# Self-attention of a decoder layer: products laid out per head, the trip of the result through DRAM taken out, scores one slot ahead

## The chip, the cores and the metric

The kernel runs on one core of a Trainium2 chip. The metric is the device time of one execution in microseconds. An execution that is profiled gives the trace; three more, without a profile, give the time to compare with.

## What is computed

The reference is a decoder layer on 64 sequences of 64 tokens with 128 features: self-attention, cross-attention and a mixture of experts, each behind a layer norm and added to x. The change touches self-attention alone, with 16 query heads in 4 groups of 4 heads (GROUPS = 4), each group with a key and a value of its own, and 8 features a head:

```python
x = x + _L0_attn_ref(_layernorm(x, axis=-1), L0_attn_Wq, L0_attn_Wk, L0_attn_Wv, L0_attn_Wo)
...
q = (x @ Wq).reshape(b, s, H, HD).transpose(0, 2, 1, 3)
k = (x @ Wk).reshape(b, s, KV, HD).transpose(0, 2, 1, 3)
v = (x @ Wv).reshape(b, s, KV, HD).transpose(0, 2, 1, 3)
k = jnp.repeat(k, GROUPS, axis=1)
v = jnp.repeat(v, GROUPS, axis=1)
attn = jnp.einsum('bhqd,bhkd->bhqk', q, k) * scale
attn = attn + slopes[None, :, None, None] * rel[None, None, :, :]
attn = jax.nn.softmax(attn, axis=-1)
out = jnp.einsum('bhqk,bhkd->bhqd', attn, v)
out = out.transpose(0, 2, 1, 3).reshape(b, s, H * HD)
return out @ Wo
```

## The kernel before

The program has stages one after another, with all engines meeting between two of them: self-attention, cross-attention with the routing, the experts, and the sum of their results. In `self_attention` the 64 sequences (batches) are taken four at a time: 16 **steps** of 4 batches, or 256 tokens. Each engine runs its own program (`pipeline` writes out the first and last steps and loops over the others, two a turn), and the engines meet only at semaphores (`wait`). On PE, ACT and DVE a step s is four **slots** (b = 0 to 3), one for each batch n = 4s + b; in a slot an engine also does pieces of work for the step before or for steps to come. An engine does its instructions in the order of the code: what stands behind an instruction that waits, waits too.

The work of one step, in the order in which the data goes:

- DVE takes mean and variance of the step's rows of x, POOL the root, DVE the normed xn; PE turns xn over into ps_t (L544), ACT copies it out twice, as xT and as its high part xT_hi (L332, L333), and DVE makes the low part xT_lo (L435). PE projects to q and k with six products (L509 to L511, into ps_proj), and v with eight small ones (L535), which ACT places in v_bd (L328). This runs two to three steps ahead.
- ACT rounds q and k to their high parts (`high_parts`, L299 and L300), DVE makes the low parts (`low_parts`, L396). SP's queue writes the parts to scratch in DRAM with eight transfers a step (L231; called the **part writes** here), and when these have landed, and the buffer's last user is done, loads them back in another layout as q_st and k_st with two (L219; the **place loads**). k_dram must have been filled with zeros once before (L208).
- For each batch PE makes the scores (L494, into ps_s, two banks), DVE their maxima for each query (L403, into z), PE turns these over (L502), ACT copies them into rows of q_st (L315), and PE makes the scores again, transposed and with the maxima taken off (L561, into the one bank ps_st). ACT takes Exp of that into probs (L309).
- One step later PE multiplies probs with the values and with ones, for the sums (L523: 8 + 8 instructions of 256 columns, four of them side by side in four strips of 32 columns of the array, one for each batch; each fp32 product shows as two records). DVE takes the reciprocals in two halves (L443) and multiplies (L447) into att.
- att lies with the batch on the partitions' strips and the head on the free axis; the output projection wants the head on the partitions. So SP writes att to scratch in DRAM (four transfers, L238), waits until they have landed, and loads attT (L241). PE multiplies it with wo (L553), and DVE adds the result to x (L423).

At the stage's end DVE, ACT and PE fold weights for the next stage (`fold_weights`), with the last residual sum behind it on DVE.

The lines that the trip consists of, on SP:

```python
for b in range(STEP):
    sp.dma_start(by_batch[1 - par][:, :, b, :], att[32 * b:32 * b + 32, 1 - par, :, :])\
      .then_inc(s_out[1 - par], 16)
wait(sp, s_out[1 - par], STEP * moved(s - 1, 1 - par))
sp.dma_start(attT[:, 1 - par, :], by_head[1 - par]).then_inc(s_move[1 - par], 16)
```

Of the kernel before, what the change touches and what calls it, by code (L numbers as in the profile page):

```python
# [11 lines left out]
P = 128  # L12
# [31 lines left out]
def live(i, n):  # L44

    return not isinstance(i, int) or 0 <= i < n
# [54 lines left out]
def self_attention(nc, x_sb, x_dram, x_loaded, later, w, sem, sb, pb):  # L101
# [30 lines left out]
    recip, att = f32("sa_recip", HG * SEQ), f32("sa_att", 2, HG, SEQ)  # L132
    attT = f32("sa_attT", 2, TOK)
# [4 lines left out]
    ps_z, ps_st = pb("ps_z"), pb("ps_st")  # L138
    ps_pv = [pb("ps_pv0"), pb("ps_pv1")]
# [11 lines left out]
    s_ST, s_exp, s_PV = sem("sa_scoresT"), sem("sa_exp_done"), sem("sa_pv_product")  # L151
    s_rec, s_att = sem("sa_reciprocal"), sem("sa_normalised")
    s_move = [sem("sa_att_moved_even"), sem("sa_att_moved_odd")]
    s_out = [sem("sa_att_out_even"), sem("sa_att_out_odd")]
    moved = lambda s, par: 8 * (s - par) + 16

    by_batch, by_head = [], []
    for n in ("even", "odd"):
        scratch = nc.dram_tensor(f"sa_scratch_{n}", (HG, 32, STEP, SEQ), FP32).ap()
        by_batch.append(scratch.rearrange("h r b q -> r h b q"))  # L160
        by_head.append(scratch.rearrange("h r b q -> (h r) (b q)"))
# [20 lines left out]
    LOADS, LATER = 7, 15  # L182

    with nc.Block() as block:

        @block.sync
        def _(sp):
            for dst, src in ((wq_raw[:, :], w["sa_wq"]), (wk_raw[:, :], w["sa_wk"])):
                sp.dma_start(dst, src).then_inc(s_qk, 16)
            for dst, src in ((ident[:, :], w["ident"]), (z[:, :, :, :], w["sa_z"]),  # L190
                             (q_rows[MAX_ROW:P, :], w["sa_q_rows"][MAX_ROW:P, :]),
                             (k_rows[MAX_ROW:P, :], w["sa_k_rows"][MAX_ROW:P, :]), (wv[:, :], w["sa_wv"]),
                             (ones_gd[:, :, :], w["sa_ones"]), (wo[:, :], w["sa_wo"])):
                sp.dma_start(dst, src).then_inc(s_wload, 16)
            rest = slice(TPS * X_PARTS[-1], TILES)
            sp.dma_start(x_sb[:, rest, :], x_dram[:, rest, :]).then_inc(x_loaded[-1], 16)
            for dst, src in ((wqT[:, :, :], w["ca_wqT"]), (wkT[:, :, :], w["ca_wkT"]), (wv_raw[:, :], w["ca_wv"]),
                             (mask_raw[:, :], w["ca_mask"]),
                             (later.wo[:, :, :], w["ca_wo"]), (later.wg[:, :], w["ff_wg"]),
# [1248 lines left out]
```

## Time and profile before

| | |
|---|---|
| median of three runs | 803.67 us (802.56 to 807.14) |
| the profiled execution | 805.75 us, its span 803.9 us |
| PE busy | 635.8 us of the span (79%) |
| DVE busy | 533.4 us (66%) |
| ACT busy | 429.5 us (53%) |
| self-attention | from the start to about 229 us |

Around the span lie 1.9 us that the trace doesn't show. The engines' busy times are sums over stages with different limits, so they say little about a change to one stage; for that the rows below show stretches of self-attention. In the timeline a row gives its start, its length (with x2 and more: of a run of such instructions, from the first start to the last end), engine, line, operation, what it writes and reads, and in brackets how long the engine had been idle before it and what ended that. SPq is SP's queue, where the length is that of issuing. A matmul's length holds some 0.2 us of running empty, beside which the next one already runs; so what a group of matmuls costs is read from its start to the start of the next.

### The profile page before, as it was taken

How to read it: one execution, taken by the hardware profiler on the slowest of the kernel's cores; microseconds unless marked ns; L12 is line 12 of the kernel's file. 1: busy time of each engine (PE TensorE's matmuls, PEld its weight loads, DVE VectorE, ACT ScalarE, POOL GpSimd, SP SyncE). 2: the span in 40 equal slices, each digit the busy share in tenths (PEclk: the TensorE clock that was granted, in tenths of full speed). 3: DMA queues.
4: the chain of work that ended last, by engine and by line, in shares of the span. 5: the costliest groups of instructions: out<-in, count | busy, mean ns of one | idle time of the engine just before them, and what ended most of it. 6: DMA issues, size and time to landing. Idle time of an engine off the chain costs nothing. (4 is left out here: it accounts for less than half of the span.)

```text
span 803.9 us, 24509 instructions
## 1 busy us (share of the span) xinstructions
PE 635.8 (79%) x8579; PEld 553.6 (69%) x8579; DVE 533.4 (66%) x1613; ACT 429.5 (53%) x958; POOL 258.3 (32%) x354
## 2 busy tenths in 40 slices
PE   2187877767749999999999999999751499999930
PEld 1165555545438888888988888888650499999930
DVE  3256656765455777888888889887754367777715
ACT  2155545544326666666666666666420377777720
POOL 2212221221021112333333333332234056767640
PEclk9999999999759999999999999999995699999975
DMA  8656456655124000000000000000004222222109
GB/s 261 171 132 147 106 140 151 150 147 130 31 79 198 9 9 16 19 20 20 20 21 20 20 20 20 14 14 12 12 22 86 48 73 75 74 73 70 52 8 313
DMA packets 81482, 60.36 MB, mean 75 GB/s; under 512 B 47552, under 2 KB 73793, under 8 KB 81168
## 3 DMA queue, kind: packets, MB, share of 16 engines
q1 hardware_dynamic: 70752, 48.10, 22.8%
q0 software_dynamic: 4544, 8.47, 3.4%
q10 hardware_dynamic: 6128, 3.02, 1.4%
q8 instruction: 35, 0.57, 0.3%
q14 instruction: 23, 0.19, 0.1%
HBM read 37.06 MB, written 23.41 MB: 75 GB/s over the span
## 5 line engine op out<-in xcount | busy, mean ns | idle before, releaser
L1168 POOL DMA_INDIRECT results_by_token<-ex_y,ex_dest x78 | 79.1, 1014 | 27.3 <-issue 25.2
L403 DVE TENSOR_REDUCE sa_z<-sa_ps_s 128x8 f32<-128x512 f32 x64 | 44.3, 691 | 62.4 <-PE sa_ps_s L494 60.3
L1279 PE MATMUL ex_o<-ex_w_now,ex_hT 128*128 128x128 f32 x624 | 75.7, 275 | 0.0
L1279 PEld LDWEIGHTS ex_o<-ex_w_now,ex_hT 128*128 128x128 f32 x624 | 72.8, 192 | 0.0
L827 DVE TENSOR_REDUCE ca_neg_max<-ca_st 128x8 f32<-128x512 f32 x64 | 43.3, 676 | 43.8 <-PE ca_st L1043 25.6
L712 POOL DMA_INDIRECT rows_by_expert<-ro_rows,ro_place_u x64 | 63.3, 989 | 22.4 <-issue 21.7
L1081 PE MATMUL ca_m<-ca_wo,ca_oT 128*128 128x128 f32 x512 | 63.8, 279 | 2.1 <-DVE ro_logits L915 2.1
L1192 ACT ACTIVATE ex_hT<-ex_h,ex_b_now 128x256 f32<-128x256 f32 x156 | 61.4, 473 | 4.0 <-PE ex_h L1268 3.5
L1268 PE MATMUL ex_h<-ex_xT_hi,ex_w_now 128*128 128x256 f32 x312 | 62.1, 297 | 1.3 <-DVE ex_xT_lo L1240 1.3
L756 ACT COPY ca_q<-ca_p 128x512 f32<-128x512 f32 x64 | 37.6, 588 | 47.6 <-PE ca_p L982 47.5
L1081 PEld LDWEIGHTS ca_m<-ca_wo,ca_oT 128*128 128x128 f32 x512 | 61.1, 195 | 2.4 <-issue 2.4
L778 ACT COPY ca_v<-ca_p 128x512 f32<-128x512 f32 x64 | 37.3, 584 | 39.5 <-PE ca_p L991 39.3
L309 ACT ACTIVATE sa_probs<-sa_ps_st 128x512 f32<-128x512 f32 x64 | 38.5, 601 | 30.0 <-PE sa_ps_st L561 29.4
L494 PE MATMUL sa_ps_s<-sa_k_st,sa_q_st 128*128 128x256 f32 x128 | 30.3, 322 | 28.3 <-DMA sa_k_st<-sa_k_scratch 28.1
L814 DVE TENSOR_REDUCE ca_sums<-ca_raised 128x8 f32<-128x512 f32 x64 | 43.5, 679 | 10.5 <-ACT ca_raised L772 9.9
L1268 PEld LDWEIGHTS ex_h<-ex_xT_hi,ex_w_now 128*128 128x128 f32 x312 | 49.2, 195 | 1.8 <-DVE ex_w_now L1237 1.7
L747 ACT COPY ca_oT<-ca_o 128x512 f32<-128x512 f32 x64 | 34.4, 589 | 29.2 <-PE ca_o L1023 28.6
L1012 PE MATMUL ca_pt<-ident,ca_probs 128*128 128x128 f32 x256 | 41.2, 275 | 10.0 <-DVE ro_place L891 6.4
L819 DVE TENSOR_TENSOR ca_probs<-ca_raised,ca_recip 128x512 f32<-128x512 f32 x64 | 45.8, 715 | 2.9
L830 DVE TENSOR_TENSOR ca_low<-ca_st,ca_neg_max 128x512 f32<-128x512 f32 x64 | 44.3, 692 | 2.2
L1012 PEld LDWEIGHTS ca_pt<-ident,ca_probs 128*128 128x128 f32 x256 | 31.3, 140 | 20.3 <-DVE ro_place L891 7.2
L1023 PE MATMUL ca_o<-ca_pT,ca_v 64*64 64x64 f32 x2048 | 44.8, 226 | 0.0
(198 smaller groups left out, 1812.8 us busy)
## 6 DMA issues: line engine op xcount, KB each, us to landing
sa_q_scratch<-sa_q_parts SPq DMA_DIRECT2D x64, 96.0 KB
sa_q_st<-sa_q_scratch SPq DMA_DIRECT2D x16, 384.0 KB, 3.8
sa_k_st<-sa_k_scratch SPq DMA_DIRECT2D x16, 384.0 KB, 4.6
ex_rows<-rows_by_expert SPq DMA_DIRECT2D x39, 130.0 KB, 2.3
w<-in_ff_w SPq DMA_DIRECT2D x2, 2048.0 KB, 10.1
co_both<-results_by_token SPq DMA_DIRECT2D x8, 512.0 KB, 7.8
ca_keys<-in_ctxT SPq DMA_DIRECT2D x16, 128.0 KB, 2.2
out_x<-x_sb ACTq DMA_DIRECT2D x8, 256.0 KB, 6.5
```

Source lines behind the costliest of these rows:

```text
L403: nc.vector.tensor_reduce(z[:, b % 2, :, MAX_ROW:MAX_ROW + G1], ps_s[b % 2][:, :].rearrange("p (a g k) -> p a g k", a=2, g=G1), axis=AX.X, ...
L712: nc.gpsimd.indirect_dma_start(rows_dram, at, out_rows[:, 1 - par, t, k, :], None)\
L814: nc.vector.tensor_reduce(sums[:, :], raised[:, old, :, :], axis=AX.X, op=ALU.add).then_inc(S["summed"], 1)
L819: tt(probs[:, old, :, :], raised[:, old, :, :], recip[:, :].unsqueeze(2).broadcast_to([P, HALF, SEQ]), ALU.mult)\
L830: tt(low[:, u % 2, :, :], scores, neg_max[:, u % 2, :].unsqueeze(2).broadcast_to([P, HALF, SEQ]), ALU.add)\
L1012: ins = nc.tensor.transpose(ps_pt[:, a * P:(a + 1) * P], probs[:, r, 2 * a:2 * a + 2, :].rearrange("p b k -> p (b k)"), ident[:, :])
L1023: ins = nc.tensor.matmul(ps_o[b][64 * h1:64 * h1 + 64, (2 * a + old) * SEQ:(2 * a + old + 1) * SEQ], v_all[keys_of, owner, tile, HD2 * h:H ...
L1081: ins = nc.tensor.matmul(ps_m[:, 0:P], oT[:, t, c // 2, c % 2, :, :].rearrange("p b q -> p (b q)"), wo[:, c, :], start=(c == 0), stop=(c = ...
L1168: nc.gpsimd.indirect_dma_start(result_dram, at, y[:, q, h, :], None, bounds_check=TOPK * BATCH * SEQ - 1, oob_is_err=False)\
L1192: nc.scalar.activation(hT[:, par, c, :], ps_h[c][:, 0:ROWS], ACT.Gelu_apprx_tanh, bias=b1_now[:, par, c:c + 1]).then_inc(S["gelu"], 1)
L1268: ins = nc.tensor.matmul(ps_h[c][:, 0:ROWS], left, right[:, par, :], start=left is hi and right is xT_hi, stop=right is xT_lo)
L1279: ins = nc.tensor.matmul(ps_o[q][:, h * P:(h + 1) * P], hT[:, q, c, h * P:(h + 1) * P], w2_now[:, (slot - 1) % SLOTS, c, :], start=(c == 0 ...
```

## The change

- **Product per head.** The step's probs are multiplied with 32 + 32 instructions of 64 columns. A strip of the array now belongs to a head of the group, and the batch goes to the free axis, so that att comes out of PSUM with the layout that wo needs. The trip through scratch (L238, L241 of before) and attT are gone. The values are multiplied in slot 1 and the ones (the sums) in slot 2; before, both stood in slot 1.
- **Banks.** ps_pv has one bank in place of two (PE waits for the step before's att, `s_att`, before it writes again); ps_st has two in place of one, so Exp of a batch and the transposed scores of the next don't wait for each other.
- **Scores ahead.** The scores of batch n + 1 stand in slot n (`scores_ahead`), in slot 3 behind the projections and the output projection.
- **Moved.** The projections from slot 0 of the next step to slot 3 (one slot earlier); `high_parts` from slot 1 to slot 0; the placing of v from slot 1 to slot 2; xT_hi is copied ahead of xT; on DVE the reciprocals and att go to slot 3, slot 0 and slot 1 of the step behind, and the residual sum ahead of the statistics.
- **Loads.** Identity joins the first group of loads, and PE begins with that group alone. The zeros of k_dram are issued ahead of the rest of x; the fifteen loads for later stages are issued in steps 0 to 2, five in each, behind the part writes.
- **Fold.** PE's part of the folding is split in two around the last output projection.

```diff
-    ps_z, ps_st = pb("ps_z"), pb("ps_st")
-    ps_pv = [pb("ps_pv0"), pb("ps_pv1")]
+    ps_z, ps_pv = pb("ps_z"), pb("ps_pv")
+    ps_st = [pb("ps_st0"), pb("ps_st1")]
...
             sp.wait_ge(s_zero, 4)
             sp.dma_start(k_dram.rearrange("x r a b g k -> (r a) x (b g k)"), zeros[0:MAX_ROW, :].unsqueeze(1).broadcast_to([MAX_ROW, 2, G1 * TOK]))\
               .then_inc(s_kzero, 16)
+            rest = slice(TPS * X_PARTS[-1], TILES)
+            sp.dma_start(x_sb[:, rest, :], x_dram[:, rest, :]).then_inc(x_loaded[-1], 16)
             sp.wait_ge(s_kzero, 16)
...
-                if live(s - 1, STEPS):
-                    wait(sp, s_att, s)
-
-                    for b in range(STEP):
-                        sp.dma_start(by_batch[1 - par][:, :, b, :], att[32 * b:32 * b + 32, 1 - par, :, :])\
-                          .then_inc(s_out[1 - par], 16)
-                    wait(sp, s_out[1 - par], STEP * moved(s - 1, 1 - par))
-                    sp.dma_start(attT[:, 1 - par, :], by_head[1 - par]).then_inc(s_move[1 - par], 16)
+                if isinstance(s, int) and 0 <= s < 3:
+                    for dst, src in of_later[5 * s:5 * s + 5]:
+                        sp.dma_start(dst, src).then_inc(s_later, 16)
...
-                if b == 1 and live(s + 2, STEPS):
+                if b == 0 and live(s + 2, STEPS):
                     high_parts(s, par)
-                if b == 1 and live(s + 1, STEPS):
+                if b == 2 and live(s + 1, STEPS):
 
                     wait(act, s_V, s + 2)
...
+                if b == 1 and live(s - 2, STEPS):
+                    wait(dve, s_rec, 2 * (s - 1))
+                    nc.vector.tensor_tensor(att[:, par, :], ps_pv[:, 0:256], recip[:, :], ALU.mult).then_inc(s_att, 1)
...
+                maxima()
+                if b == 0:
+                    residual()
+                    reciprocals(1, s - 2)
...
+                if b == 3:
+                    reciprocals(0, s - 1)
...
+            def scores_ahead(s, par, b):
+                n = STEP * s + b
+                if live(n + 1, BATCH):
+                    of, owner, m = (s + 1, 1 - par, 0) if b == 3 else (s, par, b + 1)
+                    wait(pe, s_placed[owner], placed(of, owner))
+                    wait(pe, s_reset, of - 1)
+                    wait(pe, s_max, n)
+                    for a in range(2):
+                        ins = nc.tensor.matmul(ps_s[m % 2][:, a * 256:(a + 1) * 256],
+                                               q_st[:, owner, m, 2 * a:2 * a + 2, :].rearrange("p h q -> p (h q)"),
+                                               k_st[:, owner, m, :, :].rearrange("p g k -> p (g k)"), start=True, stop=True)
+                    ins.then_inc(s_S, 1)
...
-                if b == 1 and live(s - 1, STEPS):
+                if b != 3:
+                    scores_ahead(s, par, b)
+                if b in (1, 2) and live(s - 1, STEPS):
 
                     owner = 1 - par
                     wait(pe, s_exp, STEP * s)
-                    wait(pe, s_att, s - 2)
+                    wait(pe, s_att, s - 1)
                     ones = ones_gd[:, :, :].rearrange("p g c -> p (g c)")
-                    for out in (0, 256):
+                    for m in range(STEP):
+                        cols = slice(256 * (b - 1) + SEQ * m, 256 * (b - 1) + SEQ * m + SEQ)
+                        weights = v_bd[:, owner, m, :] if b == 1 else ones
                         for gp in range(2):
-                            for m in range(STEP):
-                                weights = v_bd[:, owner, m, :] if out == 0 else ones
-                                ins = nc.tensor.matmul(ps_pv[owner][32 * m:32 * m + 32, out:out + 256],
-                                                       weights[:, 32 * gp:32 * gp + 32], probs[:, owner, m, gp, :],
-                                                       start=(gp == 0), stop=(gp == 1), tile_position=(0, 32 * m),
+                            for h in range(HG):
+                                ins = nc.tensor.matmul(ps_pv[32 * h:32 * h + 32, cols], weights[:, 32 * gp:32 * gp + 32],
+                                                       probs[:, owner, m, gp, SEQ * h:SEQ * h + SEQ],
+                                                       start=(gp == 0), stop=(gp == 1), tile_position=(0, 32 * h),
                                                        skip_group_check=True)
-                    ins.then_inc(s_PV, 1)
+                    ins.then_inc(s_v if b == 1 else s_PV, 1)
...
-                    wait(pe, s_exp, n - 1)
+                    wait(pe, s_exp, n - 2)
                     for gp in range(2):
-                        ins = nc.tensor.matmul(ps_st[:, gp * 256:(gp + 1) * 256],
+                        ins = nc.tensor.matmul(ps_st[(b - 1) % 2][:, gp * 256:(gp + 1) * 256],
```

How this moves PE's instructions, in the middle of the loop, from the end of a step (slot 3) to the middle of slot 1 of the next. Names: sa_ps_s the scores, sa_ps_z the turned maxima, sa_ps_proj the projections, sa_ps_st the transposed scores, sa_ps_pv the product with the probs. Before:

```order
L553 MATMUL sa_ps_t<-sa_wo,sa_attT 128x128 x2
L561 MATMUL sa_ps_st<-sa_q_st,sa_k_st 128x256 x2
L52 ISA
L494 MATMUL sa_ps_s<-sa_k_st,sa_q_st 128x256 x2
L502 MATMUL sa_ps_z<-ident,sa_z 128x128 x2
L52 REGISTER_ALU
L509 MATMUL sa_ps_proj<-sa_xT_hi,sa_wq_hi 128x256
L510 MATMUL sa_ps_proj<-sa_xT_hi,sa_wq_lo 128x256
L511 MATMUL sa_ps_proj<-sa_xT_lo,sa_wq_hi 128x256
```

Now:

```order
L498 MATMUL sa_ps_z<-ident,sa_z 128x128 x2
L52 REGISTER_ALU
L539 MATMUL sa_ps_proj<-sa_xT_hi,sa_wq_hi 128x256
L540 MATMUL sa_ps_proj<-sa_xT_hi,sa_wq_lo 128x256
L541 MATMUL sa_ps_proj<-sa_xT_lo,sa_wq_hi 128x256
L539 MATMUL sa_ps_proj<-sa_xT_hi,sa_wk_hi 128x256
L540 MATMUL sa_ps_proj<-sa_xT_hi,sa_wk_lo 128x256
L541 MATMUL sa_ps_proj<-sa_xT_lo,sa_wk_hi 128x256
L551 MATMUL sa_ps_t<-sa_wo,sa_att 128x128 x2
L478 MATMUL sa_ps_s<-sa_k_st,sa_q_st 128x256 x2
L560 MATMUL sa_ps_st<-sa_q_st,sa_k_st 128x256 x2
```

The first scores of the next step (L494, now L478) stood at the head of its slot 0, ahead of the projections; now they stand in slot 3 of the step before, behind projections and output projection.

PE in slots 1 and 2, where the product with the probs stands. Before:

```order
L523 MATMUL sa_ps_pv<-sa_probs,sa_v_bd 32x256 x8
L523 MATMUL sa_ps_pv<-sa_probs,sa_ones 32x256 x8
L535 MATMUL sa_ps_t<-sa_wv,sa_xT 64x32 x8
L561 MATMUL sa_ps_st<-sa_q_st,sa_k_st 128x256 x2
L494 MATMUL sa_ps_s<-sa_k_st,sa_q_st 128x256 x2
```

Now:

```order
L513 MATMUL sa_ps_pv<-sa_probs,sa_v_bd 32x64 x32
L52 REGISTER_ALU x2
L524 MATMUL sa_ps_t<-sa_wv,sa_xT 64x32 x8
L52 REGISTER_ALU
L560 MATMUL sa_ps_st<-sa_q_st,sa_k_st 128x256 x2
L52 REGISTER_ALU
L498 MATMUL sa_ps_z<-ident,sa_z 128x128 x2
L478 MATMUL sa_ps_s<-sa_k_st,sa_q_st 128x256 x2
L513 MATMUL sa_ps_pv<-sa_probs,sa_ones 32x64 x32
```

The two halves of the product, one behind the other before, now have the v product, the transposed scores, the turned maxima and the next scores between them.

SP's queue in the loop, one step. Before (sa_q_scratch and sa_k_scratch are the DRAM scratch of the parts, sa_scratch_even that of att):

```order
L219 DMA sa_q_st<-sa_q_scratch 96x1024
L219 DMA sa_k_st<-sa_k_scratch 96x1024
L52 ISA
L231 DMA sa_q_scratch<-sa_q_parts 384x1x64 x4
L231 DMA sa_k_scratch<-sa_k_parts 96x1x64 x4
L238 DMA sa_scratch_even<-sa_att 32x4x64 x4
L52 ISA
L241 DMA sa_attT<-sa_scratch_even 128x256
```

Now:

```order
L204 DMA sa_q_st<-sa_q_scratch 96x1024
L206 DMA sa_k_st<-sa_k_scratch 96x1024
L52 ISA
L214 DMA sa_q_scratch<-sa_q_parts 384x1x64 x4
L219 DMA sa_k_scratch<-sa_k_parts 96x1x64 x4
```

Five transfers and one wait for a landing are gone from the step; the next place loads follow the part writes directly.

## Rows read from the trace of the kernel before

**Rows 1.** Stretches: length; busy us of PE, PEld, DVE, ACT, POOL; clock; DMA; GB/s.

```profile
0.00:25.00 25.00, 5.65 (x32) 4.23 (x32) 9.58 (x34) 7.04 (x13) 9.10 (x16) 1.00 0.93 277
...
100.00:125.00 25.00, 18.27 (x175) 13.19 (x175) 16.39 (x38) 12.87 (x31) 5.57 (x6) 0.93 0.66 164
...
150.00:175.00 25.00, 18.94 (x216) 13.99 (x209) 17.46 (x40) 13.76 (x34) 8.10 (x8) 1.00 0.53 127
```

**Rows 2.** Timeline of one step, SP's queue and PE: start us, length us, what.

```profile
103.90 0.52 PE L494 MATMUL sa_ps_s<-sa_k_st,sa_q_st 128*128 128x256 f32 x2 [2.78 <-DMA sa_k_st<-sa_k_scratch]
...
105.35 1.88 SPq L238 DMA_DIRECT2D sa_scratch_even<-sa_att  x4
...
109.26 0.32 SPq L219 DMA_DIRECT2D sa_q_st<-sa_q_scratch  x1
```

**Rows 3.** Timeline of the head, SP's queue: two place loads.

```profile
33.00 0.33 SPq L219 DMA_DIRECT2D sa_q_st<-sa_q_scratch  x1
...
41.53 0.31 SPq L219 DMA_DIRECT2D sa_q_st<-sa_q_scratch  x1
```

**Rows 4.** Timeline of the stage: its marks, from first scores to last residual.

```profile
38.19 0.77 PE L494 MATMUL sa_ps_s<-sa_k_st,sa_q_st 128*128 128x256 f32 x2 [12.15 <-DMA sa_k_st<-sa_k_scratch]
...
202.50 0.80 PE L494 MATMUL sa_ps_s<-sa_k_st,sa_q_st 128*128 128x256 f32 x2 [2.72 <-DMA sa_k_st<-sa_k_scratch]
...
213.89 0.60 ACT L309 ACTIVATE sa_probs<-sa_ps_st 128x512 f32<-128x512 f32 x1 [0.59 <-PE sa_ps_st L561]
...
228.62 0.42 DVE L423 TENSOR_TENSOR x_sb<-sa_ps_t,x_sb 128x256 f32<-128x256 f32 x1
```

**Rows 5.** Timeline of the head, SP's queue: loads, zeros, first part write.

```profile
7.93 4.67 SPq L205 DMA_DIRECT2D ca_wqT<-in_ca_wqT  x1
...
19.52 0.43 SPq L208 DMA_DIRECT2D sa_k_scratch<-sa_zeros  x1
...
25.70 2.69 SPq L231 DMA_DIRECT2D sa_q_scratch<-sa_q_parts  x4
```

**Rows 6.** Timeline of a step without a stall: links of the chain.

```profile
113.34 0.69 PE L553 MATMUL sa_ps_t<-sa_wo,sa_attT 128*128 128x128 f32 x4
...
113.63 0.42 DVE L435 TENSOR_TENSOR sa_xT_lo<-sa_xT,sa_xT_hi 128x256 fp32r<-128x256 f32 x1
...
114.85 0.37 PE L509 MATMUL sa_ps_proj<-sa_xT_hi,sa_wq_hi 128*128 128x256 f32 x1
...
115.72 0.50 PE L561 MATMUL sa_ps_st<-sa_q_st,sa_k_st 128*128 128x256 f32 x2
...
116.91 1.07 PE L523 MATMUL sa_ps_pv<-sa_probs,sa_v_bd 128*32 128x256 f32 x16 [0.23 <-ACT sa_probs L309]
...
117.27 0.59 ACT L299 CAST sa_q_parts<-sa_ps_proj 128x512 fp32r<-128x512 f32 x1
...
117.75 0.57 ACT L300 CAST sa_k_parts<-sa_ps_proj 32x512 fp32r<-32x512 f32 x1
...
118.77 0.66 PE L535 MATMUL sa_ps_t<-sa_wv,sa_xT 128*64 128x32 f32 x16
...
119.36 0.50 PE L561 MATMUL sa_ps_st<-sa_q_st,sa_k_st 128*128 128x256 f32 x2
...
119.48 0.44 ACT L328 COPY sa_v_bd<-sa_ps_t 64x64 f32<-64x64 f32 x2 [1.16 <-PE sa_ps_t L535]
...
119.94 0.60 ACT L309 ACTIVATE sa_probs<-sa_ps_st 128x512 f32<-128x512 f32 x1
...
120.56 0.36 ACT L315 CAST sa_q_st<-sa_ps_z 32x256 fp32r<-32x256 f32 x1
...
121.40 0.44 PE L544 MATMUL sa_ps_t<-ident,sa_xn 128*128 128x128 f32 x2 [1.08 <-DVE sa_xn L428]
...
121.88 0.37 ACT L332 COPY sa_xT<-sa_ps_t 128x256 f32<-128x256 f32 x1 [0.95 <-PE sa_ps_t L544]
```

**Rows 7.** Timeline of cross-attention, PE: its small products.

```profile
300.01 0.70 PE L1023 MATMUL ca_o<-ca_pT,ca_v 64*64 64x64 f32 x32
```

More of the change, by code:

```diff
@@ L337, in body @@
                     slot(s, par, b)
[L338 to L339 removed]
+                    if isinstance(s, int) and s == -2 and b == 0:
+                        constant_rows()
             pipeline(act, -3, STEPS + 1, body, 3, 4)
@@ L405, in maxima, with residual, reciprocals @@
                                                 axis=AX.X, op=ALU.max, negate=True).then_inc(s_max, 1)
-                maxima()
+                def residual():
+                    if live(s - 3, STEPS):
+                        wait(dve, s_Wo, s - 2)
+                        rows = x_sb[:, bass.ds(TPS * (s - 3), TPS), :]
+                        nc.vector.tensor_tensor(rows, ps_t[:, 0:TOK].rearrange("p (t n) -> p t n", t=TPS), rows, ALU.add)\
+                          .then_inc(s_res, 1)
+                def reciprocals(half, step):
+                    if live(step, STEPS):
+                        wait(dve, s_PV, step + 1)
+                        if half == 0:
+                            wait(dve, s_att, step)
+                        cols = slice(P * half, P * half + P)
+                        nc.vector.reciprocal(recip[:, cols], ps_pv[:, 256:512][:, cols]).then_inc(s_rec, 1)
+                if b == 1 and live(s - 2, STEPS):
+                    wait(dve, s_rec, 2 * (s - 1))
+                    nc.vector.tensor_tensor(att[:, par, :], ps_pv[:, 0:256], recip[:, :], ALU.mult).then_inc(s_att, 1)
+                if b == 3 and live(s + 3, STEPS):
+                    wait(dve, s_xThi, s + 4)
+                    wait(dve, s_xTf, s + 4)
+                    nc.vector.tensor_tensor(xT_lo[:, 1 - par, :], xT[:, 1 - par, :], xT_hi[:, 1 - par, :].bitcast(FP32),
+                                            ALU.subtract).then_inc(s_xTlo, 1)
+                maxima()
+                if b == 0:
+                    residual()
+                    reciprocals(1, s - 2)
+                if b == 0 and live(s + 3, STEPS):
+                    if isinstance(s, int) and s + 3 in X_PARTS:
+                        dve.wait_ge(x_loaded[X_PARTS.index(s + 3)], 16)
+                    for t in range(TPS):
+                        ins = nc.vector.bn_stats(stats[:, 1 - par, t, :], x_sb[:, bass.ds(TPS * (s + 3) + t, 1), :].rearrange("p a n -> p (a n)"))
+                    ins.then_inc(s_stats, 1)
                 if b == 1 and live(s + 3, STEPS):
@@ L463, in _, with fold_weights @@
         def _(pe):
-            pe.wait_ge(s_wload, 16 * LOADS)
-            def fold_weights():
-                pe.wait_ge(s_later, 16 * LATER)
-                pe.wait_ge(s_max, BATCH)
-                for c in range(4):
+            pe.wait_ge(s_qk, 48)
+            def fold_weights(part):
+                if part == 0:
+                    pe.wait_ge(s_later, 16 * LATER)
+                    pe.wait_ge(s_max, BATCH)
+                for c in (0, 1) if part == 0 else (2, 3):
                     wait(pe, s_scaled, c - 1)
@@ L541, in slot @@
                     wait(pe, s_xTf, s + 3)
-                    wait(pe, s_xThi, s + 3)
                     for t in range(TPS):
```

172 lines of the change are left out of this document (64 added, 108 removed).

## Prediction

> **What bounds the kernel now.** Only self-attention changes, so I read first where it starts and ends. Its first scores start at 38.19 us; the last step's first scores at 202.50; the last Exp ends at 213.89 + 0.60 = 214.5; the last residual sum ends at 229.0 [rows 4]. So: a head of 38.2 us, fifteen step periods in 164.3 us (10.95 us each), a drain of 12.0 and a tail of 14.5. The windows show no full engine in the steps: in 150 to 175 us PE is busy for 18.9 of 25, DVE 17.5, ACT 13.8, the DMA engines 0.53 of the time. In the first 25 us the DMA engines are: 0.93 [rows 1]. The head is thus bound by transfers, the steps by something that is full by another measure.
>
> The timeline of one step tells which. SP's queue issues, behind its eight part writes, four att writes from 105.35, and the next place loads only at 109.26. From 105.35 to 109.26, 3.9 us, SP serves only the trip of att through DRAM, issuing or waiting for the first half to land. The place loads come late for it: PE stood still for 2.78 us until k_st had landed at 103.90 [rows 2]. The same queue before the trip exists, in the head: place loads at 33.00 and at 41.53, 8.53 us apart, with the eight writes and their landing in between [rows 3]. So SP's cycle is 8.5 us without the trip and above 10 with it, and 8.5 + 3.9 is more than a step because the writes' landing hides in the trip.
>
> **What the change does, part by part.**
>
> *The trip removed.* SP's cycle falls to 8.5 us. Place loads land 5.2 us after their issue (33.00 to 38.19 [rows 3, 4]). For a step whose first scores start at 0, the loads of the next one are released by a transposed product done at about 2.3, and by the landing of writes whose issue starts at about 4.6 of the step before, so about 2 in this one: they land at 7.5. SP would then allow 8.5 to 9.
>
> *The order on PE.* The next limit is the chain through PE, ACT and DVE. I walk it with durations of rows 6; time 0 is the first scores of a step, now the second last work of slot 3. The transposed scores behind them start at 0.23, and Exp follows 0.58 later (119.36 to 119.94), at 0.8; it takes 0.60, the copy of the rows 0.36, so 1.75. PE's next transposed scores wait for this, until 1.8. ACT now has the high parts here (moved from slot 1 to slot 0): 0.48 + 0.57 (117.27, 117.75), until 2.9. That pushes the Exp of the step's last batch from 2.4 to 2.9; it ends at 3.5 and releases the values product. That takes 1.1 (below), until 4.65; the v product 0.59 (118.77 to 119.36), until 5.25; transposed scores, then 0.58, Exp 0.60, rows 0.36, the two copies of v 0.44: 7.2. On PE itself the same point (two transposes, scores, the sums product) is reached at 7.25. Then the turning of xn; ACT takes it 0.48 later (121.40 to 121.88), two copies of 0.37 in 0.64, DVE's low half 0.42, together until 8.9. The six projections take 0.87 (114.85 to 115.72) less some 0.1 of waiting, the output projection 0.69 less its 0.25 of draining, so 10.1: the next step's first scores. **A full step takes 10.1 us**, and the place loads, there at 7.5, have 2.6 to spare. DVE works for 17.5 of 25 us in 40 instructions [rows 1], 0.44 each. The values product also waits for att of two steps before, because one bank ps_pv has taken the place of two. DVE reaches it after the maxima (from 0.45), the residual, a reciprocal and two statistics: six times 0.44 later, at 3.1, when PE waits for Exp until 3.55 anyway. That is a new wait with 0.5 us of cover; what is late beyond it costs PE as much in every step, and everything queued behind the product on PE (v, transposed scores, the sums) with it.
>
> *Many small products.* A step's product was 8 + 8 instructions of 256 columns, each shown as two records; now 32 + 32 of 64 columns. The two blocks took 118.77 - 116.91 = 1.86 [rows 6]. No row has 32-column weights with 64 moving columns. The nearest are two: ca_o (64x64, 64 columns) has 32 records in 0.70 us, and with the last one's own 0.22 taken off, 0.48 for 31 steps, 15 ns a record [rows 7]; the v product (64-column weights) has 16 in 0.66, less 0.22, 29 ns [rows 6]. I take 15: ca_o also runs four side by side, and has the same 64 columns. So 64 x 15 = 0.95, with the change to whole weights 1.1 a block, 2.2 a step: 0.35 more than before, already in the walk. The other bound is 1.9 a block.
>
> *A rule that speaks against it.* The Trainium skill, "TensorE: Matmul & The Clock Gate", section "Wait — 56ns, not 53.3ns?", says that matmuls never start less than about 25 ns apart, however small. An estimate by this page: a block would take 64 x 25 = 1.6 us, a step 1.3 more, sixteen steps 20 us more, 794 in place of 774. This case's trace does not agree: ca_o starts its records 15 ns apart [rows 7], where several tiles of the array run side by side.
>
> *Scores ahead, two banks for transposed scores.* They cost nothing by themselves (the same instructions) and take the chain scores, maxima, turning out of a slot; their worth is in the walk. While the place loads are late nothing is won by them; when they are early, the stall of 2.78 goes, and with it the lower clock behind it (granted 0.93 in 100 to 125, 1.00 in 150 to 175 [rows 1]).
>
> *Head.* The zeros that k_dram needs are issued at 19.52, behind fifteen loads for later stages, and let the first part writes go at 25.70 [rows 5]. Now they stand behind the stage's own weights alone: by the shapes 1.25 MB, 0.38 MB of x from ACT's queue and 0.77 MB of zeros, 2.4 MB, 8.7 us at 277 GB/s [rows 1]; with some 3 us until the first transfer runs they have landed by about 12. The rest of x (1.7 MB, 6.1 us) is queued behind them. Writes that follow it may be held, as the wqT load behind x was for 4.67 us at 7.93 [rows 5]; I take them as held until half of x has gone, 14.6. From the first write to the first place load took 33.00 - 25.70 = 7.3 [rows 3, 5], the landing 5.2: first scores at 27 (25 if not held), 11.2 earlier. The first step's own projections are ready before that, since PE no longer waits for the last of the stage's weights. The fifteen loads come back in steps 0 to 2; the five of step 0 are 2.27 MB, 8 us of DMA ahead of step 2's place loads. Of that 2.6 lies in their slack and more in the shorter step 1 before it.
>
> *Drain and tail.* Scores ahead shorten the drain: by the same walk, 10.5 for 12.0. The tail is the folding of the weights, a chain between ACT and DVE that starts behind the last att; the two blocks take as long at the lower clock, a residual sum stands between the reciprocals: 0.6 more. The trip of the last att was hidden behind this folding, so its removal gains nothing there.
>
> **Sum.** Head -11.2. Periods: the first 8.5 (SP's cycle [rows 3], no product yet), the second 11.2 (late loads), eleven of 10.1, then 8.2 and 7.5 (no turning and projecting for a step to come): 146.5 for 164.3, so -17.8. Drain -1.5, tail +0.6. Together -29.9 from the profiled execution's 805.75: 775.8. The median of the three runs is 2.1 below that execution, so 773.8 beside it: **774 us**.
>
> **Rivals.**
> 1. The compute chain was the floor of a step all along, and the trip hidden: warm steps of before already had place loads only just in time. Periods would stay at some 10.7 for eleven steps, 6.5 more: 781; with the early steps too slow as well, head and drain alone are gained: 791. For it: PE, DVE and ACT were nearly as busy as in my walk. Against it: 2.78 us of standing still in a step [rows 2].
> 2. My walk has too many links in a row; SP's cycle bounds: periods of 9, 1.1 less in eleven steps: 762. For it: rows 3. Against: each link waits for a semaphore that the code names.
> 3. The small products run between the paces of the two rows, at 22 ns: 7 ns more for 2,048 records, 14 us: 788. For it: four streams of all 128 rows each, where ca_o has two of 64. Against it: before, such streams ran side by side with no loss (32 records of 256 columns in 1.86 [rows 6]). An estimate by that page of the Trainium skill is the 794 above.
> 4. Not faster: the small products run at the pace of the v product or worse. Each ns a record costs 128 x 16 = 2,048 ns; at 29 ns that is 29 us, and all gain is gone: 803. Above some 30 ns a record it is slower. For it: the v product has full 128 rows, as these have. Against it: its weights have twice the columns of these, and ca_o, with 64 columns and four tiles, runs at 15.
>
> **How the numbers follow.** Forecast 0.57; rival 1 0.16 ; rival 2 0.12; rival 3 0.06; rival 4 0.09 (half of it within 0.5%, half slower). A measurement of this kernel tells some 0.5% (4 us) from no change. Faster: 0.91; same 0.04; slower 0.05. The range takes in the forecast, rivals 1 and 2 (0.85 together): 761 to 792. The forecast's own range, from the hold in the head (2) and 0.3 us a step, is 769 to 779.
>
> **What would show it.** First scores at 25 to 27 us; from step 3 on, 10.1 us between the first scores of steps, with no wait of PE for k_st above 0.3; values and sums blocks of 1.0 to 1.2 us each, at 14 to 16 ns a record; SP waiting for PE and DVE, not for scratch; ACT's Exp behind the high parts; stage end near 199 us. I am wrong if the small products' pace is above 20 ns, if PE waits for att (DVE late by more than 0.5), if the place loads still end a wait each step, or if the granted clock falls in the steps.

## The result, and the profile after

The changed kernel takes 795.44 us (median of 7 runs, 793.30 to 799.62) beside 804.90 for the kernel before (802.42 to 809.09): a ratio of 0.9887, 95% interval 0.9853 to 0.9920. The forecast was 774, in a range of 761 to 792. The direction is right; 9 us were gained instead of some 30, and the time lies outside the range.

The marks of the stage after, from the timeline; they answer to [rows 4]:

```profile
26.55 1.22 PE L478 MATMUL sa_ps_s<-sa_k_st,sa_q_st 128*128 128x256 f32 x4 [0.29 <-DMA sa_k_st<-sa_k_scratch]
...
191.22 0.50 PE L478 MATMUL sa_ps_s<-sa_k_st,sa_q_st 128*128 128x256 f32 x2
...
201.25 0.60 ACT L292 ACTIVATE sa_probs<-sa_ps_st 128x512 f32<-128x512 f32 x1 [0.60 <-PE sa_ps_st L560]
...
214.41 0.42 DVE L394 TENSOR_TENSOR x_sb<-sa_ps_t,x_sb 128x256 f32<-128x256 f32 x1
```

First scores come 11.6 us earlier. But the fifteen periods, from the first scores of step 0 to those of step 15, take 191.22 - 26.55 = 164.7 us, as long as before (164.3). The drain to the end of the last Exp is 10.6 us (12.0 before), the tail from there to the end of the last residual 13.0 (14.5). What follows the last residual took 577.5 us in this execution, 574.9 in that of before and 574.2 in a second one of the changed kernel, so it only scatters. **The steps gained nothing.** Their periods, from one step's first scores to the next one's: 9.5, **14.8**, 10.5, **12.7**, 11.1, **13.4**, 11.1, then six of 10.5 and 10.8 in turn with a 10.3 at their end, 10.4 and 7.9.

What PE waited for from 26 to 200 us (total, times, longest):

```profile
PE sa_ps_proj L539 <- DVE sa_xT_lo L411: 10.7, 13, 0.9
PE sa_ps_st L560 <- ACT sa_q_st L298: 9.8, 17, 0.8
PE sa_ps_pv L513 <- ACT sa_probs L292: 6.9, 13, 0.6
PE sa_ps_pv L513 <- issue: 6.2, 3, 2.3
PE sa_ps_s L478 <- DMA sa_k_st<-sa_k_scratch: 5.0, 2, 4.7
PE sa_ps_t L532 <- DVE sa_xn L432: 4.6, 8, 0.8
```

The first three are links of the forecast's chain. The last three, 15.8 us, are not in it. Of the wait for k_st 4.7 us are one wait, at the end of period 1, in front of step 2's first scores. SP's queue and PE there, in the timeline (late loads are the fifteen for later stages):

```profile
36.62 0.45 SPq L224 DMA_DIRECT2D ca_wqT<-in_ca_wqT  x1
...
38.78 0.71 SPq L224 DMA_DIRECT2D ca_wo<-in_ca_wo  x1
39.59 0.93 SPq L204 DMA_DIRECT2D sa_q_st<-sa_q_scratch  x1
...
50.80 0.58 PE L478 MATMUL sa_ps_s<-sa_k_st,sa_q_st 128*128 128x256 f32 x1 [4.74 <-DMA sa_k_st<-sa_k_scratch]
```

Place loads issued at 39.6, behind five late loads, let PE go only at 50.8: 11.2 us for what took 5.2 in the head before [rows 3, 4].

The wait for "issue" (PE waits for nothing that the profile shows) is three gaps inside the sums block, the product with ones, in steps 3, 5 and 13 (timeline):

```profile
69.67 0.52 PE L513 MATMUL sa_ps_pv<-sa_probs,sa_ones 128*32 128x64 f32 x18 [1.58 <-issue]
...
94.19 0.43 PE L513 MATMUL sa_ps_pv<-sa_probs,sa_ones 128*32 128x64 f32 x16 [2.27 <-issue]
...
182.07 0.35 PE L513 MATMUL sa_ps_pv<-sa_probs,sa_ones 128*32 128x64 f32 x9 [2.30 <-issue]
```

No data is waited for in the middle of a block whose weights and probs are there. The page's list of queues has one that brings instructions; its packets, MB and share before and after:

```profile
q8 instruction: 35, 0.57, 0.3%
```

```profile
q8 instruction: 43, 0.70, 0.4%
```

and in the 2.5 us from 67.2 to 69.7, around the first gap, one of them lands, as one does around each of the other two:

```profile
q8 instruction: 1, 0.02, 2.4%
```

PE shows 10115 records where it had 8579: 96 more in each of 16 steps. PE's loop takes steps 4 to 11, two a turn; what stands before and behind it is straight code, and so new, and steps 4 and 5 are the loop's first turn. The packets of q8 go with that: eight from 30 to 100 us, none from 100 to 160, in the loop's later turns, five from 160 to 200. The row doesn't name the engine that a packet is for, and most of the thirteen have no gap behind them.

The wait for xn comes from DVE, where the normalising of xn now meets POOL's reset (L262, which sets rows of q_st back to zero) in all twelve steps from 40 us on; PE waits for it in eight. Timeline of the step from 109.6:

```profile
114.79 2.25 DVE L432 TENSOR_SCALAR sa_xn<-x_sb,sa_mean_var,sa_rstd 128x128 f32 x2
114.81 1.89 POOL L262 TENSOR_TENSOR sa_q_st<-sa_zeros 4x1024 fp32r<-4x1024 f32 x1
...
117.10 0.44 PE L532 MATMUL sa_ps_t<-ident,sa_xn 128*128 128x128 f32 x2 [0.46 <-DVE sa_xn L432]
```

Before, POOL's reset was over 1.3 us ahead of xn in this step (0.2 to 0.4 in most others), and the same two instructions took 0.59:

```profile
108.27 1.89 POOL L279 TENSOR_TENSOR sa_q_st<-sa_zeros 4x1024 fp32r<-4x1024 f32 x1
111.42 0.59 DVE L428 TENSOR_SCALAR sa_xn<-x_sb,sa_mean_var,sa_rstd 128x128 f32 x2
```

Now both are let go by the same event, POOL's rstd.

### The profile page after: what moved, and what is told of

Its sections match the earlier page's. It is cut to its first block and busy times, and to the rows that moved or that the text cites. A ratio compares the mean times of both kernels' runs of the same rounds, so it can differ in the third digit from the quotient of the medians.

```text
span 792.3 us, 27493 instructions
## 1 busy us (share of the span) xinstructions
PE 633.6 (80%) x10115; PEld 569.9 (72%) x10115; DVE 549.5 (69%) x1613; ACT 428.6 (54%) x958; POOL 258.6 (33%) x354
## 5 line engine op out<-in xcount | busy, mean ns | idle before, releaser
L778 ACT COPY ca_v<-ca_p 128x512 f32<-128x512 f32 x64 | 37.4, 584 | 39.6 <-PE ca_p L991 39.6
L814 DVE TENSOR_REDUCE ca_sums<-ca_raised 128x8 f32<-128x512 f32 x64 | 43.5, 679 | 10.6 <-ACT ca_raised L772 9.9
L1268 PE MATMUL ex_h<-ex_xT_lo,ex_w_now 128*128 128x256 f32 x156 | 45.1, 289 | 0.0
```

Of the source, the lines that this page charges most:

```text
L814: nc.vector.tensor_reduce(sums[:, :], raised[:, old, :, :], axis=AX.X, op=ALU.add).then_inc(S["summed"], 1)
L1268: ins = nc.tensor.matmul(ps_h[c][:, 0:ROWS], left, right[:, par, :], start=left is hi and right is xT_hi, stop=right is xT_lo)
```

## The experiments

Theory A: the chain of 10.1 us is right, and three costs that it lacks take back what the steps gain: late loads, PE's instructions, POOL beside DVE. Its rival is a floor: the steps can't be shorter, whatever is taken out. In the table, "periods" is the sum of the fifteen, from the trace. Kernels of one group ran on one chip beside the kernel before, whose median differs between groups: within a group the medians compare, across groups the ratios.

| group | kernel | median us | before us | ratio, 95% interval | periods us |
|---|---|---|---|---|---|
| 1 | e1_head | 798.80 | 801.17 | 0.9986, 0.9959 to 1.0014 | 169.4 |
| 1 | e2_reset | 788.84 | 801.17 | 0.9853, 0.9820 to 0.9885 | 157.0 |
| 1 | e3_late | 787.24 | 801.17 | 0.9849, 0.9813 to 0.9886 | 157.6 |
| 1 | e4_loop6 | 793.18 | 801.17 | 0.9905, 0.9874 to 0.9936 | 166.3 |
| 2 | e5_loop2 | 790.31 | 800.61 | 0.9888, 0.9858 to 0.9917 | 161.7 |
| 2 | e6_all | 779.27 | 800.61 | 0.9738, 0.9715 to 0.9760 | 152.2 |
| 2 | e7_head_late | 790.98 | 800.61 | 0.9877, 0.9854 to 0.9901 | 159.7 |
| 2 | e8_high | 789.61 | 800.61 | 0.9864, 0.9825 to 0.9903 | 165.0 |
| 3 | e9_straight | 789.59 | 800.08 | 0.9860, 0.9819 to 0.9902 | 159.6 |
| 3 | e10_wide | 778.34 | 800.08 | 0.9728, 0.9694 to 0.9762 | 147.4 |
| 4 | e11_before | 801.25 | 801.28 | 1.0001, 0.9974 to 1.0027 | 161.2 |
| 4 | e12_after | 793.08 | 801.28 | 0.9898, 0.9865 to 0.9931 | 164.8 |
| 5 | e13_wide_no_reset | 781.69 | 804.67 | 0.9719, 0.9682 to 0.9757 | 153.4 |
| 5 | e14_wide_no_late | 783.50 | 804.67 | 0.9725, 0.9684 to 0.9765 | 154.6 |
| 5 | e15_wide_loop4 | 777.47 | 804.67 | 0.9673, 0.9639 to 0.9708 | 148.5 |

**How firm the marks are.** Both kernels, profiled once more.

> The kernel before, unchanged, profiled once more to see how far its marks differ between executions (its single times lay between 796 and 809 us). Theory A (its steps vary, since its place loads end a wait in some steps and not in others): the head ends at 38 us as before, the fifteen periods take 158 to 164 us instead of 164.3, and the part behind the last residual is 574 to 576 us; ratio 0.997 to 1.003. Rival (the steps are the same every time, and the rest of the program varies): periods 164 to 165 us, the rest 570 to 578.

> The changed kernel, unchanged, profiled once more. If its gaps are fixed by its program (instructions, late loads, reset), periods 1, 3 and 5 are again the long ones (13 to 15, 12 to 13, 13 to 14 us), step 13 has a gap of about 2 us, and the fifteen take 161 to 166 us; first scores at 26 to 28. Rival (the gaps are chance): they lie in other steps. Ratio 0.985 to 0.992.

The steps before vary (161.2 and 164.3), those of the change hardly (164.8 and 164.7), with long periods and gaps in the same steps (13.9, 13.8 and 13.2 in periods 1, 3 and 5). They belong to its program. The forecast was made from an execution of before that was 3 us on the long side. Head and tail are less firm: first scores at 37.3 and 38.2 before, at 28.5 and 26.6 after, so the head gains 8.8 to 11.6; the tail takes 14.6 twice before, but 14.6 and 13.0 after, so no gain in it is shown.

**The new start alone**, in the kernel before; in e7 the late loads stand behind the last place loads (e7 against e1):

```diff
-                if isinstance(s, int) and 0 <= s < 3:
-                    for dst, src in of_later[5 * s:5 * s + 5]:
+                if isinstance(s, int) and s == STEPS - 2:
+                    for dst, src in of_later:
```

> The kernel before with the new start alone (zeros ahead of the rest of x, the late weights behind the part writes of the first three steps, PE starting on the projections' weights); its steps keep the way through DRAM, the wide products and the scores in their own slot. First scores at 26 to 28 us instead of 38.2. Theory A (the head is all that the change gained, and the fifteen steps gave nothing net): 793 to 798 us, ratio to before 0.986 to 0.992, as the whole change. Theory B (the steps gained too, and the tail lost it again): 800 or more, since a head 11 us earlier would then not come out at the end.

> The kernel before with the new start alone, and the late loads behind the last place loads. Theory A (the late loads among the steps are what took the head's 10 us back in the run with the new start alone): period 1 at 10 to 11.5 instead of 15.99, first scores at 27 to 28.5, last residual at 215 to 219, ratio to before 0.985 to 0.990. Rival (the steps before, with their way through DRAM, fall behind anyhow): period 1 or the next ones stay long, ratio 0.994 or more.

Both theories of e1 fell, that all that was gained is the head and that the tail lost it again (the tail takes 13.0): the new start with late loads in steps 0 to 2 gains nothing that can be told, as period 1 grows to 16.0. Without them among the steps it gains 9.6 us, as much as the whole change. So late loads eat most of the head. With them among the steps, the rest of the change gains some 0.010 of the ratio (0.9986 to 0.9887; the periods fall from 169.4 to 164.7). With them out of the steps in both kernels it gains nothing that can be told (e7 0.9877, e3 0.9849); with the other two costs out as well, 0.014 (e6 0.9738).

**The late loads out of the changed kernel**: the same diff.

> The changed kernel, with all fifteen late loads put behind the last place loads (step 14) instead of behind the part writes of steps 0 to 2. Theory A (the five large ones keep step 2's place loads from landing until 50.8): period 1 falls from 14.8 to 10.5 to 11.5 us, the PE wait of 4.74 us for k_st goes, and with a little in periods 0 and 2 the time is 3 to 5 us less, 790 to 793. Rival (the place loads are late for their own part writes, or PE waits for its instructions there anyway): period 1 stays above 13, 794 to 797. A loss is possible at the end if the late weights, 2.27 MB from about 172 us on, are not there when PE turns them at about 203.

Period 1 falls to 9.9, the wait for k_st in it goes. The sum falls by 7.1 us, more than expected: the periods behind it, 2 to 5, gain too, 0.3 to 0.9 each.

**POOL's reset behind xn:**

```diff
                     if live(s + 3, STEPS):
                         wait(pool, s_rstd, s + 4)
+                        wait(pool, s_xn, s + 4)
```

> The changed kernel, with POOL's reset of the queries' rows held until DVE has made xn. Theory A (the two collide, and xn's 2.25 us in place of 0.59 delay the turning of xn, the projections and the next step's scores): xn back to 0.6 us, PE's wait for xn in the steps gone, periods of 10.47 and 10.80 us become 10.0 to 10.2, in all 4 to 7 us less: 788 to 792. Rival (xn has slack, another wait takes the place): xn 0.6 us, but periods and time as they were, 794 to 797.

Theory A held. A step of this kernel, in the timeline:

```profile
108.64 0.69 POOL L251 TENSOR_TENSOR sa_rstd<-sa_var_eps,sa_half 128x2 f32<-128x2 f32 x1
109.44 0.58 DVE L433 TENSOR_SCALAR sa_xn<-x_sb,sa_mean_var,sa_rstd 128x128 f32 x2
...
110.26 1.89 POOL L263 TENSOR_TENSOR sa_q_st<-sa_zeros 4x1024 fp32r<-4x1024 f32 x1 [0.92 <-DVE sa_xn L433]
...
111.39 0.41 PE L533 MATMUL sa_ps_t<-ident,sa_xn 128*128 128x128 f32 x2
```

xn takes 0.58, PE no longer waits for it, and the loop's periods are 10.1 and 10.2 where they were 10.5 and 10.8.

**PE's instructions.** The loop starts at step 6, 2 or 10 instead of 4 (e9 with the reset and late loads of e6): the same work in the same order, with more or less of it straight code.

```diff
-            pipeline(pe, -3, STEPS + 2, body, 3, 4)
+            pipeline(pe, -3, STEPS + 2, body, 3, 2)
```

e5, e6, e10 and e13 to e15 also have one small DVE instruction more, so that the residuals' count starts at one.

> The changed kernel, with PE's loop starting two steps later (steps 4 and 5 written out too; the same work in the same order). Theory A (the three gaps of 1.58, 2.27 and 2.30 us in the middle of the sums block are PE waiting for its instructions, which straight code needs anew in every step): one or two more such gaps in steps 5 to 8, a period or two of 12 to 13.5 us more, 2 to 6 us slower, 797 to 802. Rival (the gaps come from something else, for example the sums' own data): gaps where they were, 794 to 797.

> The changed kernel, with PE's loop starting two steps earlier (steps 2 and 3 in the loop; the residuals' count starts at one so that no wait is on zero). Theory A (the gaps in the sums block are PE waiting for instructions that it has not had before): steps 4 and later run from what the loop's first turn brought in, so of the gaps in steps 3 and 5 at most one is left, no earlier gap is new, and the one in step 13 stays; period 5 falls from 13.4 to 10.5 to 11.2 us, 2 to 4 us less, ratio to before 0.983 to 0.987 where the changed kernel has 0.9887. Rival (something else): two gaps of 1.6 to 2.3 us in steps 3 and 5 as they were, ratio as before within 0.002.

> As the run with all three, but PE's loop starts at step 10 instead of step 2, so that eight more steps are straight code; the work and its order are the same. Theory A (PE waits for its instructions in straight code, in about every second step): some four more gaps of 1.6 to 2.5 us in the sums block, in steps 5, 7, 9, 11 or so, each with part of a us of lower clock behind it; periods with a gap 12 to 13.5 us, the fifteen 160 to 165 us instead of 152.2, ratio to before 0.983 to 0.991 where the run with all three has 0.9738. Rival (the gaps have another cause): one gap as there, 150 to 155 us, ratio 0.971 to 0.977.

e4 has a new gap of 2.15 us in step 7, the first turn of its loop; e5 has kept step 3's, now the first turn of its loop (2.49), and lost that in step 5, and also step 13's, which should have stayed. Their times can't be told from the changed kernel's by the ratios, though 2 to 6 us more and 2 to 4 less had been expected. e9 against e6, 0.9860 and 0.9738, can: periods longer by 7.4 us for straight code alone. Its gaps:

```profile
66.48 0.52 PE L514 MATMUL sa_ps_pv<-sa_probs,sa_ones 128*32 128x64 f32 x18 [2.21 <-issue]
...
90.21 0.35 PE L514 MATMUL sa_ps_pv<-sa_probs,sa_ones 128*32 128x64 f32 x9 [2.21 <-issue]
...
112.18 0.41 PE L533 MATMUL sa_ps_t<-ident,sa_xn 128*128 128x128 f32 x2 [1.65 <-issue]
```

There is another of 2.47 at 165.5, but none in steps 9 and 11, where they were expected. The packets of q8 go with the straight code: from 100 to 160 us, where the changed kernel has none, e9 has

```profile
q8 instruction: 8, 0.13, 1.0%
```

and every gap over 1.5 us in the changed kernel's two traces, e4, e5, e6 and e9 has such a packet under way at its start, but for one in e12 that has it 0.3 us later. That straight code makes the gaps is shown, what puts one in a given step is not.

**All three costs out:** e2, e3 and e5 together.

> The changed kernel with all three: reset after xn, late loads behind the last place loads, PE's loop from step 2. Theory A (three separate costs took what the shorter steps gave): periods of 9.5, 9.9, then 10.0 to 10.3 with one of about 12 early and one at step 13, 150 to 153 us for the fifteen where the changed kernel takes 164.7; last residual of the stage at 201 to 204 us; ratio to before 0.974 to 0.979, about 785 us on the first scale. Rival (a floor: whatever is taken out, the chain through PE, ACT and DVE keeps the steps): no better than the better of the single ones, 0.984 to 0.987.

The floor fell: 0.9738. One gap is left, in step 3, and period 3 takes 13.4 us.

**The sums block with fewer instructions**, on top of e6: its weights are the same ones for all four batches, so one product takes the four.

```diff
+                    if b == 2:
+                        for gp in range(2):
+                            for h in range(HG):
+                                ins = nc.tensor.matmul(ps_pv[32 * h:32 * h + 32, 256:512].rearrange("p (m q) -> p m q", m=STEP),
+                                                       ones[:, 32 * gp:32 * gp + 32],
+                                                       probs[:, owner, :, gp, SEQ * h:SEQ * h + SEQ],
...
```

> As the run with all three, but the sums block is 8 products of 256 columns (all four batches of the step at once, since their weights are the same ones) instead of 32 of 64; the values block stays. It streams the same columns with 48 records fewer and 96 instructions fewer in a step. The wide block before took four sets of four products 0.22 us apart, so about 0.9 to 1.0 us instead of 1.1. Theory A (PE's instructions are the early gap): the gap of 2.3 us in step 3 goes or shrinks below 1 us, period 3 at 10 to 11.5 instead of 13.41, the other periods 0.1 to 0.2 less; ratio 0.967 to 0.972. Rival: the gap stays where it is, other periods 0.1 to 0.2 less, ratio 0.971 to 0.975.

The sums block of step 3 in e6, behind its gap, and in e10:

```profile
65.42 0.61 PE L515 MATMUL sa_ps_pv<-sa_probs,sa_ones 128*32 128x64 f32 x26 [2.31 <-issue]
```

```profile
64.15 1.07 PE L513 MATMUL sa_ps_pv<-sa_probs,sa_ones 128*32 128x256 f32 x16
```

The gap is gone, period 3 is 10.0, no later gap is left in the steps, and the periods sum to 147.4. The other periods are not shorter, as 0.1 to 0.2 had been expected: the block of 16 wide records takes 1.07, that of 64 narrow ones 1.10. The ratio, 0.9728, is on the rival's side of the expectation and can't be told from e6's; the trace decides for theory A.

**One cost put back at a time** into a version without any (e15 is e10 with the loop from step 4, as in the change).

> The best version (reset after xn, late loads last, PE's loop from step 2, sums block of 8 wide products), with POOL's reset back where the change has it. Theory A (the collision by itself costs 0.4 to 0.7 us in every step): periods of 10.4 to 10.8 us again in place of 10.1, the fifteen 152 to 156 us where the best version takes 147.4, ratio to before 0.977 to 0.983 (best version 0.9728). Rival (it costs only together with the other two): 147 to 149 us, ratio 0.971 to 0.975.

> The best version, with the late loads back behind the part writes of steps 0 to 2. Theory A (they alone hold the place loads of step 2): period 1 at 12.5 to 14 us in place of 9.90, periods 0, 2 and 3 up by 0 to 1 each, the fifteen 150 to 153 us, ratio 0.976 to 0.980. Rival (the place loads would catch up where nothing else is late): period 1 below 11, ratio 0.971 to 0.975.

> The best version, with PE's loop from step 4 again, as in the change (four steps of straight code more than the loop needs are back: two at its start). Theory A (with 96 instructions fewer in a step PE is fed in time, so the loop's start hardly matters now): no gap over 1.2 us in the sums block, the fifteen 147 to 149 us, ratio 0.970 to 0.976. Rival (it is the number of straight steps that counts): a gap of 1.5 to 2.5 us in step 3 or 5, 150 to 154 us, ratio 0.976 or more.

Against e15, of the same group: the reset costs 153.4 - 148.5 = 4.9 us in periods and 4.2 in the median, the late loads 6.1 and 6.0 (period 1 is 14.0 again). e13 and e14 have the loop from step 2, e15 from step 4; against e10, which has it from step 2 as well but is of another group, the periods are 6.0 and 7.2 longer. The single times of e13 (780.8 to 782.4) lie clear of those of e15 (776.3 to 779.6), those of e14 (778.3 to 785.0) only for the most part. The ratios that e13 and e14 had been expected to give did not come: 0.9719 and 0.9725 can't be told from e10's 0.9728, so the costs rest on the marks and on the medians of the same group. e15 has no gap: once the sums block is short, the loop's start hardly matters. Its 1.1 us more than e10 in the periods are in the last one, where PE waits 1.95 us for k_st. **e15 takes 777.47 us, ratio 0.9673 (0.9639 to 0.9708)**, faster than both kernels; it can't be told from e10 (0.9694 to 0.9762).

**The high parts a slot later**, as they stood before:

> The changed kernel with the high parts back in slot 1 on ACT, some 2.5 us later in the step. The forecast gave the place loads 2.6 us to spare, so by it nothing is lost or a little (ACT's Exp gains 1.1 us at the step's start, the place loads land with no spare): periods as they are within 0.3 us, ratio 0.987 to 0.991. Rival (the part writes and place loads bind at once): PE waits 0.5 to 2 us for k_st in most steps, periods of 11 to 12, ratio 0.995 or more.

No loss that can be told: periods 165.0, ratio 0.9864. Of the loop's periods from 7 on, one is 11.3 for 10.8, the others 10.5 to 10.8 as in the change; new waits for k_st stand only in front of the last two steps (0.48 and 3.05 us). In the loop the place loads had that slack.

## Why the prediction was wrong, step by step

**The step that failed** is "eleven of 10.1" with "the second 11.2": it takes the walk of one steady step for all of them. The walk itself holds: with the narrow blocks of the forecast, e6's loop periods are 10.1 and 10.2. e10 has 9.5, 9.9, eleven of 10.14 on average, 7.8 and 8.7: 147.4 for the forecast's 146.5. That its last residual ends at 199.5 for "near 199" is in part luck, since its first scores come 1.9 us later than forecast and its tail is 2.2 shorter. In the changed kernel the eleven take 11.1 each and the second 14.8. Left out or mis-sized were:

- *Late loads.* Called 1.1 us ("2.6 lies in their slack and more in the shorter step 1"). Measured 6.1 against e15 and 7.2 against e10: the place loads took 11.2 us to land, and the periods behind were long too.
- *PE's instructions.* Not in the sum at all: only the products' pace was priced, not that PE has to be brought 96 more records' instructions in each straight step. The gaps are 6.2 us by themselves; with the narrow sums block replaced (e6 to e10) 4.8 us go even where only one was left. Behind the gaps in steps 3 and 5 the clock falls too, as was named under "wrong if": granted are 0.50 from 72 to 74, the lower of its two levels, and 0.58 from 95 to 98. Behind the gap in step 13 it doesn't (1.00 from 175 to 200), and behind the wait for k_st it does (0.65 from 51 to 56). The same projection takes 0.41 behind the first gap and 0.28 in the warm step:

```profile
72.43 0.41 PE L541 MATMUL sa_ps_proj<-sa_xT_lo,sa_wq_hi 128*128 128x256 f32 x1
```

```profile
119.22 0.28 PE L541 MATMUL sa_ps_proj<-sa_xT_lo,sa_wq_hi 128*128 128x256 f32 x1
```

- *POOL's reset.* Not moved in the code, so not priced; but with DVE at xn earlier in the step, rstd lets both go at once. Measured 4.9 us against e15 and 6.0 against e10.

- *The first period.* Called 8.5, SP's cycle; it takes 9.5 here and in e10. No run shows why.

The three costs, 4.9 + 6.1 + 4.8 = 15.8, stand against 164.7 - 148.5 = 16.2 between the changed kernel and e15. That they come so close is in part chance: the 4.8 was measured with the loop from step 2. Taken out of the changed kernel one at a time they give 7.7, 7.1 and 3.0 (e2, e3, e5), 17.8 in all, and together 12.5 (e6), so they overlap.

**What held.** The head: -11.6 for -11.2 in this execution, -8.8 in the second. The drain: 10.6 for 10.5. No wait for k_st in periods 2 to 14: SP's queue no longer binds. The pace of small products, in the timeline of the step from 109.6; they answer to the block in [rows 6]:

```profile
112.31 0.59 ACT L292 ACTIVATE sa_probs<-sa_ps_st 128x512 f32<-128x512 f32 x1
...
112.46 0.42 DVE L407 TENSOR_TENSOR sa_att<-sa_ps_pv,sa_recip 128x256 f32<-128x256 f32 x1
...
113.03 1.10 PE L513 MATMUL sa_ps_pv<-sa_probs,sa_v_bd 128*32 128x64 f32 x64 [0.61 <-ACT sa_probs L292]
...
115.54 1.10 PE L513 MATMUL sa_ps_pv<-sa_probs,sa_ones 128*32 128x64 f32 x64
```

1.10 less the last one's 0.22 over 63 steps is 14 ns a record for the 15 taken from [rows 7], so rivals 3 and 4 and the rule that spoke against the change are out. Whether PE waits for att is open, by hundredths: att ends at 112.88 and the Exp that the product also waits for at 112.90. The cover of 0.5 us in the forecast was thus none: it counted the time at which DVE reaches att (3.1) and not att's own 0.42. No loss by it can be told. ACT's Exp does stand behind the high parts, at no cost that e8 shows; no run shows it in a kernel without the three costs. The tail was called 0.6 longer; it took 13.0 and 14.6 for 14.6, and no run shows the 0.6.

**Rival 1** said "with the early steps too slow as well, head and drain alone are gained: 791". Of all the forecasts that is the nearest in number (795.44 was measured), but by luck: it held the chain for the floor, and e6, e10 and e15 went through that floor.

## What to carry to other kernels

A walk through one steady step prices one steady step: before multiplying it, ask of the first steps what else is issued there, and of every step which other engine the same semaphore lets go. More instructions cost more than their pace where the code is straight, since they must be brought while a dense block uses them up; fewer and wider instructions for the part whose weights allow it take that back, a loop that starts early a part of it. A load that is only moved out of a head has to be given a place where nothing is queued behind it: here behind the last place loads.

## What the hardware showed

- DVE's normalising of xn beside POOL's tensor_tensor: the first of its two instructions takes up to 2.07 us in place of 0.34 and ends within 0.1 us of POOL's end, the second takes 0.33. POOL's takes 1.89 us with or without it. Duration (min, median, max) of this tile's instructions in the changed kernel's steps:

```profile
L432 DVE TENSOR_SCALAR sa_xn<-x_sb,sa_mean_var,sa_rstd x14: 332/1165/2072, 104.1 to 169.6; 128x128 f32 x12, 128x128 f32<-128x128 f32 x2
```

  The Trainium skill, "SBUF — State Buffer", section "Who interferes with whom", says that VectorE and GpSimd share a pair of ports; a VectorE instruction in a two-port mode contends for it, whoever issues first holds it for the whole instruction while the other stands still, and tensor_scalar is among those that can enter such a mode. The trace agrees in that POOL's instruction keeps its 1.89 us and DVE's lasts until POOL's end. That DVE's stands still all that time isn't shown: it ends less than 0.1 us behind POOL's, where it needs 0.34 alone. Nor is the order: DVE's starts 0.02 us ahead of POOL's in the row at 114.79, and is the longer for it.
- PE stands still for 1.0 to 2.7 us (the gaps above 1 us of all runs) for its instructions in some steps where straight code, or a loop's first turn, has two blocks of 64 records. The Trainium skill, "Runtime: NRT & Kernel Launch", section "Instruction fetch mechanics", calls the crossing into the next block of instructions mostly hidden. The changed kernel's trace agrees by count, with three gaps for thirteen packets from 30 to 200 us; where it isn't hidden, in PE's dense blocks, it costs 1.58, 2.27 and 2.30 us.
- Four strips of the array side by side take 64 records of 64 columns in 1.10 us and 16 of 256 columns in 1.07.
